# Cross-attention and quantised feed-forward: the queries' x turned by DMAs instead of TensorE

## The diff under test

From batch 3 on, ScalarE writes the normalised x straight into the bank that TensorE's transposes filled before. The high and low halves are taken there by tokens, into a new buffer `xs`, and a transposing DMA from the sync queue brings both halves of one token tile (128 x 1024 f16) into `xt`. TensorE's XT step does nothing from batch 3 on, but keeps its place in the ring of banks. Both xn steps stand directly ahead of their xthi, the moments (bn) and the statistics (stat) are made two batches ahead instead of three, stat stands behind norm1 on GpSimd, and the two sums of sizes of a pair of batches (sumc) follow each other. Loads of x wait for the banks of the batch before. Some semaphores that carried one signal each are shared; in the feed-forward stage nothing else changes.

```diff
+FROM_TOKENS = 3
-ACT_LINE = ("xn2_0-2 Vev0 pte3-1 exps0 xn2_1-2 othi3-1 xn0+2 ytev0-2 Vev1 raw3 pte0 exps1 othi0 cthi0+2 cthi1+2 "
-            "raw0+1 ytev1-2 exps2 pte1 xthi0+2 raw1+1 whi othi1 pte2 exps3 xthi1+2 xn1+3 raw2+1 othi2")
-DVE_LINE = ("otlo2-1 max0 rope2 wqb recip0 wqc otlo3-1 ctlo1+1 peak-2 max1 rope3 bn0+3 recip1 bn1+3 otlo0 max2 "
+ACT_LINE = ("xn2_0-2 Vev0 pte3-1 exps0 xn2_1-2 othi3-1 ytev0-2 Vev1 raw3 pte0 exps1 othi0 cthi0+2 cthi1+2 "
+            "raw0+1 ytev1-2 exps2 pte1 xn0+2 xthi0+2 raw1+1 whi othi1 pte2 exps3 xn1+2 xthi1+2 raw2+1 othi2")
+DVE_LINE = ("otlo2-1 max0 rope2 wqb recip0 wqc otlo3-1 ctlo1+1 peak-2 max1 rope3 bn0+2 recip1 bn1+2 otlo0 max2 "
-POOL_LINE = "stat+2 stat2-2 norm3-1 norm0 wdeq res-1 norm1 norm2"
+POOL_LINE = "stat2-2 norm3-1 norm0 wdeq res-1 norm1 stat+2 norm2"
...
-    ACT_AFTER[i, SUM_AT[0][0], SUM_AT[0][1]] = [("sumc", 0, 2 * k)]
-    ACT_AFTER[i, SUM_AT[1][0], SUM_AT[1][1]] = [("sumc", 0, 2 * k + 1)]
+    ACT_AFTER[i, "raw", 0] = [("sumc", 0, 2 * k), ("sumc", 0, 2 * k + 1)]
...
+        xs = buf("xs", [P, TT, 2, D], F16)
...
             def load_x(i):
-                if i > 0:
+                if i > FROM_TOKENS:
+                    for t in range(TT):
+                        await_full(sp, "XT", t, i - 1)
+                elif i > 0:
                     sp.wait_ge(xn_ready, 2 * i)
...
+            def turn_x(t, i):
+                if not FROM_TOKENS <= i < BATCH:
+                    return
+                await_full(sp, "QK", GROUPS - 1, i - 2)
+                await_free(sp, "XT", t, i)
+                sp.dma_start_transpose(xt[:, i % 2].rearrange("p s c t -> p (s c) t")[:, :, t * P:(t + 1) * P],
+                                       xs[:, t].rearrange("p s d -> p (s d)")).then_inc(x_turned[t], 16)
...
             for i in range(BATCH + 2):
-                if i >= 1 and i + 3 < BATCH:
-                    load_x(i + 3)
...
+                turn_x(0, i + 2)
...
+                if i >= 1 and i + 3 < BATCH:
+                    load_x(i + 3)
+                turn_x(1, i + 2)
...
                 if name == "xtlo":
+                    if i >= FROM_TOKENS:
+                        dve.tensor_tensor(xs[:, g, 1, :], banks[:, b, :], xs[:, g, 0, :], ALU.subtract).then_inc(emptied[b], 1)
...
                 if name == "xn":
                     act.wait_ge(stat_ready, i + 1)
+                    if i >= FROM_TOKENS:
+                        b, n = BANK["XT", g, i, 0]
+                        act.wait_ge(emptied[b], n)
+                        act.activation(banks[:, b, :], x_in[:, g, :], ACT.Identity, bias=shift[:, g:g + 1],
+                                       scale=rstd[:, g:g + 1]).then_inc(filled[b], 1)
...
                 if name == "xthi":
                     b = await_full(act, "XT", g, i)
+                    if i >= FROM_TOKENS:
+                        if i > FROM_TOKENS:
+                            act.wait_ge(x_turned[g], 16 * (i - FROM_TOKENS))
+                        act.activation(xs[:, g, 0, :], banks[:, b, :], ACT.Copy).then_inc(x_hi, 1)
+                        continue
...
-                if name in ("XT", "YT", "WT"):
+                if name == "XT" and i < FROM_TOKENS or name in ("YT", "WT"):
...
                         for t in range(TT):
-                            await_free(pe, "XT", t, i)
+                            if i < FROM_TOKENS:
+                                await_free(pe, "XT", t, i)
+                            else:
+                                pe.wait_ge(x_turned[t], 16 * (i - FROM_TOKENS + 1))
```

More of the change, by code:

```diff
@@ L127 @@
              "exps0 hi4 raw2 cthi1+1 cthi0+1 raw3 xthi1+1 hi5 xthi0+1 Vev1 exps1 Vev0 xn0+2 raw0+1 pte0 sumc+2 "
-             "othi0 exps2 pte1 raw1+1 xn1+2 othi1 xthi0+2 sumc+3 xthi1+2 exps3 pte2 cthi1+2 cthi0+2 raw2+1 othi2 "
-             "xn1+3")
+             "othi0 exps2 pte1 raw1+1 xn1+2 othi1 xthi0+2 sumc+3 xthi1+2 exps3 pte2 cthi1+2 cthi0+2 raw2+1 othi2")
 DVE_BEGIN = ("bn1 bn0 dsum0 rs dsum1 scale0 ctlo0 lo1 xtlo0 lo0 ctlo1 xtlo1 lo2 bn1+1 lo3 rope0 bn0+1 max0 rope1 "
              "scale1 scale2 bn1+2 bn0+2 lo4 recip0 ctlo1+1 max1 xtlo1+1 ctlo0+1 xtlo0+1 rope2 recip1 rope3 max2 "
-             "otlo0 rope0+1 recip2 lo5 max3 otlo1 xtlo0+2 xtlo1+2 scale3 bn1+3 bn0+3 recip3 rope1+1 ctlo0+2")
+             "otlo0 rope0+1 recip2 lo5 max3 otlo1 xtlo0+2 xtlo1+2 scale3 recip3 rope1+1 ctlo0+2")
 POOL_BEGIN = "stat+1 norm0 stat+2 norm1 norm2"
-SUM_AT = (("raw", 0), ("raw", 1))
 LATE_SETS = [(2 * k - 3, k) for k in range(2, BATCH // 2)]
@@ L279, in attend @@
         x_hi, c_hi, c_ready, heads_hi = sem("x_hi"), sem("c_hi"), sem("c_ready"), sem("heads_hi")
+        x_turned = [sem(f"x_turned{t}") for t in range(TT)]
         raw_used, rotated = sem("raw_used"), sem("rotated")
@@ L284, in attend @@
         w_dequantised, parts_stored = sem("w_dequantised"), sem("parts_stored")
-        dve_step, act_step = sem("attn_dve_step"), sem("attn_act_step")
+        dve_step = keep["dve_step"]
         block = ctx.enter_context(nc.Block())
@@ L428, in _ @@
         def _(dve):
-            done = Tally()
+            done = keep["dve_done"] = Tally()
             def link(ins):
@@ L492, in _ @@
                     dve.wait_ge(x_hi, ACT_COUNT["xthi", g, i])
-                    dve.tensor_tensor(xt[:, i % 2, 1, :, g * P:(g + 1) * P], banks[:, b, :].rearrange("p (c o) -> p c o", c=DC),
-                                      xt[:, i % 2, 0, :, g * P:(g + 1) * P], ALU.subtract).then_inc(emptied[b], 1)
+                    if i >= FROM_TOKENS:
+                        dve.tensor_tensor(xs[:, g, 1, :], banks[:, b, :], xs[:, g, 0, :], ALU.subtract).then_inc(emptied[b], 1)
+                    else:
+                        dve.tensor_tensor(xt[:, i % 2, 1, :, g * P:(g + 1) * P], banks[:, b, :].rearrange("p (c o) -> p c o", c=DC),
+                                          xt[:, i % 2, 0, :, g * P:(g + 1) * P], ALU.subtract).then_inc(emptied[b], 1)
                 if name == "ctlo":
@@ L615, in _ @@
                     act.wait_ge(stat_ready, i + 1)
-                    act.activation(xn[:, g, :], x_in[:, g, :], ACT.Identity, bias=shift[:, g:g + 1],
-                                   scale=rstd[:, g:g + 1]).then_inc(xn_ready, 1)
+                    if i >= FROM_TOKENS:
[3 more added lines that the diff above has]
+                                       scale=rstd[:, g:g + 1]).then_inc(filled[b], 1)
+                    else:
+                        act.activation(xn[:, g, :], x_in[:, g, :], ACT.Identity, bias=shift[:, g:g + 1],
+                                       scale=rstd[:, g:g + 1]).then_inc(xn_ready, 1)
                 if name == "xthi":
                     b = await_full(act, "XT", g, i)
+                    if i >= FROM_TOKENS:
[3 more added lines that the diff above has]
+                        continue
                     act.activation(xt[:, i % 2, 0, :, g * P:(g + 1) * P], banks[:, b, :].rearrange("p (c o) -> p c o", c=DC),
@@ L972, in feed_forward @@
         down_banks = banks[:, :, :, :].rearrange("p (g a) h n -> p g (a h) n", g=2)
-        x_scaled, x_rounded, xq_ready = sem("x_scaled"), sem("x_rounded"), sem("xq_ready")
+        row_backed, x_rounded, xq_ready = sem("row_backed"), sem("x_rounded"), sem("xq_ready")
         w_in = [sem(f"w_in{b}") for b in range(2)]
@@ L984, in feed_forward @@
         joined, top_spread, top_ready = sem("joined"), sem("top_spread"), sem("top_ready")
-        u_backed = sem("u_backed")
-        g_scaled, u_scaled = sem("g_scaled"), sem("u_scaled")
+        g_u_scaled = sem("g_u_scaled")
         gate_in = [sem(f"gate_in{b}") for b in range(2)]
@@ L1001, in feed_forward @@
         down_filled, summed = sem("down_filled"), sem("summed")
-        y_stored = [sem(f"y_stored{t}") for t in range(TG)]
-        dve_step = sem("dve_step")
+        y_stored = keep["y_stored"]
+        dve_step = keep["dve_step"]
         block = ctx.enter_context(nc.Block())
@@ L1380, in evacuate @@
                                scale=row_back[:, m:m + 1]).then_inc(staged, 1)
-            act.wait_ge(x_scaled, 1)
+            act.wait_ge(row_backed, 1)
             round_x(0)
@@ L1412, in load_early @@
                 act.dma_start(shaped(unit, place_of(unit)), up_of(unit)).then_inc(u_in[j], 16)
-            act.wait_ge(u_backed, 1)
+            act.wait_ge(row_backed, 2)
             for t in range(NP):
@@ L1423, in _ @@
                     if c == 0:
-                        act.wait_ge(g_scaled, 1)
+                        act.wait_ge(g_u_scaled, 1)
                         act.activation(crest_gate[:, :], crest[:, 0:1], ACT.Copy, scale=sc["g_per"]).then_inc(crest_step, 1)
@@ L1453, in _ @@
             sizes(21)
-            act.wait_ge(u_scaled, 1)
+            act.wait_ge(g_u_scaled, 2)
             for k, unit in enumerate(unit_order):
@@ L1500, in _ @@
         def _(dve):
-            done = Tally()
+            done = keep["dve_done"]
             def link(ins):
@@ L1582, in _ @@
```

(14 more changed lines are left out.)

## The program it belongs to

```
x = x + attention(layernorm(x), ctx, ctx)     # q from x, k and v from ctx; rotary, causal softmax, Wo
x = x + ffn(layernorm(x))                     # 4-bit block weights, 16-bit activations, gate * sigmoid(gate) * up
```

## Baseline

| | |
|---|---|
| median of 3 runs | 1466.08 us (1464.41 to 1467.42) |
| profiled execution: its own time, span | 1461.69 us, 1459.9 us |
| mean granted TensorE clock | 0.978 of full speed |
| busy 200 to 300 us: TensorE, VectorE, ScalarE, GpSimd | 98.29, 90.26, 87.43, 53.08 us |
| busy 400 to 500 us: TensorE, VectorE, ScalarE, GpSimd | 97.60, 91.64, 89.11, 53.51 us |

### Profiler output for the unedited kernel

One profiled execution on the slowest core, in us unless ns is written; L12 is line 12 of the kernel. 1 busy time (PEld: TensorE's weight loads), 2 busy tenths in 40 slices (PEclk: granted clock), 3 DMA queues, 4 the chain that ended last, 5 costly groups with the idle time before them and its releaser, 6 DMA issues.

```text
span 1459.9 us, 26532 instructions
## 1 busy us (share of the span) xinstructions
PE 1361.1 (93%) x10084; PEld 779.4 (53%) x10084; DVE 1181.3 (81%) x1921; ACT 966.2 (66%) x2027; POOL 361.9 (25%) x454
## 2 busy tenths in 40 slices
PE   5899999999999999989999999999999319999999
PEld 5667777777766677654444444444444104444444
DVE  7978899999999988866888887888899998655441
ACT  7988989898989888764422224999889883222200
POOL 1555555555555555510111110000000000000000
PEclk9999999999999999999999999999999759999999
DMA  6011111212211111144333333766789999666632
GB/s 254 30 59 59 67 73 74 73 74 73 74 68 47 56 45 45 56 148 161 107 136 117 129 118 137 253 242 242 253 309 321 405 394 358 226 234 237 219 101 87
DMA packets 101567, 224.89 MB, mean 154 GB/s; under 512 B 8768, under 2 KB 21184, under 8 KB 99776
## 3 DMA queue, kind: packets, MB, share of 16 engines
q1 hardware_dynamic: 100864, 219.00, 42.1%
q10 hardware_dynamic: 576, 4.19, 0.8%
HBM read 140.32 MB, written 82.84 MB: 153 GB/s over the span
## 4 chain that ended last, share of the span: by engine, by line
PE 33%; DVE 10%; issue 6%; ACT 5%; DMA 2%; SPq 0%; POOL 0%; POOLq 0%; ACTq 0%; DVEq 0%
PE ffn_banks L1322 17%; PE ffn_banks L1300 16%; DVE qg L1647 4%; ACT qg L1434 2%; DVE ffn_peaks L1524 2%; DMA ffn_ring<-gates_dram 2%; ACT ffn_ring L1438 1%; ACT ffn_rest L1379 1%; DVE ffn_rest L1645 1%; DVE ffn_ring L1625 1%; DVE ffn_rest L1624 0%; DVE ffn_wide L1517 0%; DMA signs_dram<-qg 0%; ACT ffn_ring L1362 0%; DVE ffn_rises L1522 0%
## 5 line engine op out<-in xcount | busy, mean ns | idle before, releaser
L1300 PE MATMUL ffn_banks<-ffn_wide,ffn_rest 128*128 128x512 f16 x2304 | 498.6, 379 | 1.4 <-DVE ffn_wide L1517 1.4
L1300 PEld LDWEIGHTS ffn_banks<-ffn_wide,ffn_rest 128*128 128x128 f16 x2304 | 225.5, 98 | 274.4 <-issue 2.0
L1322 PE MATMUL ffn_banks<-ffn_rest,ffn_wide 128*128 128x512 f16 x1152 | 248.8, 379 | 0.8 <-DVE ffn_wide L1682 0.8
L647 ACT ACTIVATE qg<-score_banks,neg_max 128x128 f32<-128x128 f32 (+1 forms) x512 | 208.4, 463 | 5.0 <-DVE neg_max L518 5.0
L1322 PEld LDWEIGHTS ffn_banks<-ffn_rest,ffn_wide 128*128 128x128 f16 x1152 | 112.6, 98 | 136.8 <-DVE ffn_wide L1682 1.1
L421 POOL TENSOR_TENSOR qg<-qg,per_sum 128x256 f32<-128x256 f32 x127 | 110.1, 867 | 232.7 <-DVE per_sum L522 232.7
L1477 ACT ACTIVATE ffn_u_steps<-ffn_ring,ffn_scales 128x1024 int16<-128x1024 f32 x48 | 55.0, 1148 | 151.3 <-DMA ffn_ring<-ups_dram 133.6
L1379 ACT ACTIVATE ffn_rest<-ffn_banks,ffn_row_back 128x1024 f32<-128x1024 f32 x66 | 72.8, 1104 | 90.4 <-PE ffn_banks L1300 86.8
L423 POOL TENSOR_TENSOR qg<-qg,per_sum 128x512 f32<-128x512 f32 x127 | 132.6, 1044 | 0.0
L647 ACT ACTIVATION_READ_ACCUMULATOR qg<-score_banks,neg_max 128x1 f32 x512 | 128.6, 251 | 0.0
L656 ACT ACTIVATE pt<-ring_banks 128x512 f32<-128x512 f32 x128 | 72.5, 622 | 30.1 <-PE ring_banks L798 30.1
(11 more groups left out here) (204 smaller groups left out, 2659.6 us busy)
## 6 DMA issues: line engine op xcount, KB each, us to landing
ffn_ring<-ups_dram SPq DMA_DIRECT2D x44, 512.0 KB, 5.9
ups_dram<-ffn_rest SPq DMA_DIRECT2D x42, 512.0 KB, 3.7
ffn_wide<-ups_dram SPq DMA_DIRECT2D x13, 1024.0 KB, 14.0
gates_dram<-ffn_rest SPq DMA_DIRECT2D x24, 512.0 KB, 2.6
ffn_ring<-gates_dram SPq DMA_DIRECT2D x24, 512.0 KB, 4.8
signs_dram<-qg SPq DMA_DIRECT2D x24, 512.0 KB, 4.5
qg<-signs_dram SPq DMA_DIRECT2D x48, 256.0 KB, 7.5
ffn_rest<-w_parts_dram SPq DMA_DIRECT2D x36, 256.0 KB, 4.5
```

The source lines that it names most:

```text
L647: last = act.activation(prob[:, s % 2, h, lo:hi], score_banks[:, h, lo:hi], ACT.Exp, bias=neg_max[:, s % 2, part, h:h + 1], accum_out=row_ ...
L1300: last = pe.matmul(banks[:, pair_of(s), half, :], w[:, m % 2, wp, c, :], xq[:, xp, n, c, :], start=(k == 0), stop=(k == 3 * DC - 1))
L1322: last = pe.matmul(down_banks[:, g % 2, t, :], oq[:, g % 2, op, m, t * P:(t + 1) * P], w_down[:, wp, wk, c], start=(start and k == 0), sto ...
```

## Expected

The prediction took TensorE to bound the attention stage: 26 tiles of 0.47 us give at most 12.2 us, of which about 9.5 us would arrive because of a second loop. It forecast 1456.5 us, range 1452 to 1467.

## Measured

Run time stayed within half a per cent, up by 0.19%.

| | before | after |
|---|---|---|
| median of 20 runs each | 1465.34 us (1463.16 to 1468.23) | 1468.18 us (1466.32 to 1470.55) |
| profiled execution: its own time, span | 1461.69 us, 1459.9 us | 1467.77 us, 1466.0 us |
| mean granted TensorE clock | 0.978 | 0.979 |

The ratio is 1.0019, 95% interval 1.0012 to 1.0026: the kernel became slower by some 2.8 us, where 9.5 us less were forecast; the range ended at 1467 us. The profiled execution of before was 1.5 us faster than the fastest of its 20 runs, so the two traces lie 6.1 us apart where the medians lie 2.8 apart, and differences read between them are too large by some 3 us in all, or about 0.2 us for each batch if that is spread evenly.

What follows compares the result with a forecast made beforehand.

Steps and rivals of the forecast that it cites:

- TensorE sets the pace: Attention stage: TensorE is the limit, busy 97.6 to 99 us of every 100.
- 12.2 us: Most the change can bring: TensorE's transposes of two token tiles, 0.47 us each, in 13 batches.
- What is added is no new work on ScalarE or VectorE … It is latency: Normalisation writes a bank, both copies stay; added is only the chain low half, DMA, projections.
- the rows with 0.5 us to spare: GpSimd's normalisation ends at 406.54; the second half of transposes needing it comes about 0.5 us after 406.56.
- the deadline for the latency: Second tile's low half ends at 403.97, projections start at 417.48: 13.5 us, some 0.7 lost by normalising later.
- The strongest way to a slower kernel: DMA over 13 us or delaying loads; projections wait some 2 us in 13 batches: 1480 us; slower had chance 0.15.
- the discount for the second loop: Loop over ScalarE and GpSimd at almost the same period: only three quarters or so of 12.2 us arrives.

## Review

### Why the prediction was wrong

The kernel before took 1465.34 us, the changed one 1468.18; 1456.5 was forecast.

**The main cause** is the place of the second sum of context sizes on ScalarE. The change put it directly behind the first, ahead of the exponentials of group 2, in six batches; before, it stood behind the next projections' copies, just ahead of a wait for TensorE. With this one line put back the changed kernel took 1460.04 us, ratio 0.997 (0.9958 to 0.9982); with this one line alone changed, the kernel before took 1469.81 us, ratio 1.0036 (1.0022 to 1.005). By the ratios this is 5 to 7 us. In the trace the step takes 1.06 us, and the time from the scores of group 2 to their first exponential grows from 3.68 to 5.02 us; TensorE then waits 0.55 us for a copy directly behind the second sum and 0.93 us for the copies behind the exponentials.

**Right: TensorE sets the pace, and its time is worth nearly what it measures.** The prediction read this from 97.6 to 99 us busy of every 100, and took about 9.5 of 12.2 us. The 12.2 rest on one tile of 0.47 us; of the 26 tiles in that trace twenty hold TensorE for only 0.43 or 0.44 us, so all together are some 11.5 us. With three of the four transposes of each tile left out of the kernel before (an estimated 8.6 us of TensorE, 7.2 by its busy time), it took 1455.73 us, ratio 0.9936 (0.9921 to 0.9951). With the sums apart and the low half behind other VectorE work, the changed kernel took 1454.64 us, ratio 0.9944 (0.9927 to 0.996), about 8 us less than before. Most of the forecast gain exists; the two losses told here and below outweighed it.

**Wrong: "What is added is no new work on ScalarE or VectorE … It is latency".** No work was added, but the order of work on ScalarE changed, and the prediction priced that at nothing. It read the row in which TensorE waits 0.53 us for GpSimd and named the loop behind it (transposes, copies, exponentials, normalisation, transposes), then did not go through the diff of ScalarE's list for steps that enter this loop. The sum of sizes does: 1.06 us of work, moved into the loop six times from a place where ScalarE still waited 0.48 us for TensorE afterwards. (The prediction put that row one batch later than the rows with 0.5 us to spare; it is 20 us later, at head group 1, and a batch takes some 37.5 us.)

**Wrong: the deadline for the latency.** The prediction compared the end of the low half with the start of the projections and found 13.5 us. That margin was real: the DMAs landed in 4.0 us and nothing waited for them. The nearer deadline was on VectorE itself. It runs its list in order, so the low half's wait for ScalarE, up to 1.10 us and 12.8 us over 13 times, held up the block maxima of the weights, a low half of the heads' outputs, and the score maxima of group 0. At the turn from batch 8 to batch 9 those started 2.69 us behind the scores instead of 1.14. With the low half put behind the block maxima, the changed kernel took 1462.82 us, ratio 0.9982 (0.9973 to 0.9992), some 5 us less than without that edit.

**The strongest way to a slower kernel was the wrong one.** It was a transposing DMA of over 13 us. The longest took 5.9.

**Right in size, but not for the reason given: the discount for the second loop.** The prediction took a quarter off, because that loop ran at almost TensorE's period in the kernel before. There it took nothing off: with three of four transposes left out, 9.4 us came (7.2 to 11.6) for the estimated 8.6. But in the changed kernel with both losses repaired some 8 us arrive of 11.5. In that kernel TensorE's waits for GpSimd's normalisation come to 10.6 us between 100 and 560 us, 2.8 more than in the kernel before; at group 1 in batches 4 to 13 they grew from 3.8 us in all to 7.7. In batch 8 the trace shows why: the addition of the residual on GpSimd no longer waits for its load, meets VectorE's rotary multiplication (2.96 us instead of 1.22) where before it met the step behind it (2.12 us instead of 0.69), and the reciprocal that the normalisation needs comes 0.32 us later behind the scores. This chain is read from the traces; no run changed it alone.

What stays open: the earlier addition of the residual and the place of the statistics behind another GpSimd step were not tried by themselves.

### What to carry to other kernels

When engines run fixed lists, read a diff's reordering as carefully as its new operations: ask of every step that changed place which step now stands behind it, and whether that step is in the loop that refills the bottleneck engine. A wait costs nothing only where nothing on the same in-order list is urgent, so the margin is to be measured at the next urgent step of the waiting engine, not at the consumer of the data. If a change takes work off the bottleneck and the time does not fall, look for new waits of that engine batch by batch and stretch by stretch. Here the stretch told the causes apart: the sums lengthened the one from group 2 to 3 (13.29 us, 12.03 with the sums apart), the waiting low half those at groups 0 and 1 (9.47 and 7.92 us, 9.21 and 7.00 with it later). Most of the loss fell in the same odd batches for both.

### What the runs showed of the hardware

A transposing DMA of 256 KB within SBUF landed in 4.0 us (3.1 to 5.9), while a plain 256 KB store to HBM landed in 2.1 us and a plain 256 KB load in 2.6 us in the same kernel (medians from 100 to 560 us). The packets under 512 B grew from 8768 to 36224, which is 1056 for each of the 26 transposes. The Trainium skill, "Advanced Engine Details and Errata", section X-Bar Transpose (TRN2), has transposing DMAs as fast as regular ones; from issue to landing the runs here show 1.5 to 2 times the time of these plain transfers, and the measurement decides.

VectorE's rotary multiplication, 1.17 to 1.23 us in most places, took 2.97 us in four batches of after, where GpSimd had just begun to add the residual. The two rows of after, VectorE and then GpSimd:

```profile
412.07 1.22 DVE L523 TENSOR_TENSOR turns<-qg,tables 128x1024 f32<-128x1024 f32 x1
...
421.05 2.97 DVE L523 TENSOR_TENSOR turns<-qg,tables 128x1024 f32<-128x1024 f32 x1
```

```profile
420.58 2.35 POOL L421 TENSOR_TENSOR x_res<-x_res,bias_row 128x1024 f32<-128x1024 f32 x1
```

GpSimd's step ended at 422.93; from 421.05 to there are 1.88 us, and 1.22 us more would be 3.10. So it looks as if VectorE did nearly nothing until GpSimd was done. The Trainium skill, "SBUF — State Buffer", section SBUF: two separate sides, says that a VectorE instruction with two SBUF inputs and a GpSimd instruction that reads SBUF share one pair of ports, and that the one that starts first holds it for its whole length; these rows agree, 2.97 against 3.10 us.
